# Four stages of a decoder rewritten from a loop over batches to one program over all four batches

**Profile.** The page is one execution under the profiler, slowest core; times in us unless marked ns, Lnnn a source line. Parts: engine busy times, 40 slices in busy tenths (PEclk is TensorE's granted clock), DMA queues, the critical chain, the costliest instruction groups (busy, mean ns, idle before and its releaser), DMA issues. The chain is left out here.

```text
span 6127.4 us, 101046 instructions
## 1 busy us (share of the span) xinstructions
PE 5326.1 (87%) x37850; PEld 3423.5 (56%) x37850; DVE 2843.8 (46%) x5984; ACT 2348.2 (38%) x5264; POOL 1989.6 (32%) x2881
## 2 busy tenths in 40 slices
PE   5787786888676699999999999999998799889998
PEld 3464453433333366666666666666666455567775
DVE  3444351111222266666666566666665666641112
ACT  3353351111211355554555555554553455511110
POOL 1131130000000155655555555555555433220002
PEclk9898888998777799999999999999999899979999
DMA  3000002000010000000000000000000000024553
GB/s 87 0 0 0 0 0 84 0 0 5 10 42 4 19 15 16 16 13 17 16 16 16 17 16 7 16 16 16 16 15 23 28 5 1 1 89 158 176 178 129
DMA packets 150742, 196.79 MB, mean 32 GB/s; under 512 B 36368, under 2 KB 104720, under 8 KB 150288
## 3 DMA queue, kind: packets, MB, share of 16 engines
q1 hardware_dynamic: 116048, 143.59, 7.5%
q10 hardware_dynamic: 29136, 30.54, 1.5%
q0 software_dynamic: 5120, 16.78, 0.8%
HBM read 154.06 MB, written 36.83 MB: 31 GB/s over the span
## 5 line engine op out<-in xcount | busy, mean ns | idle before, releaser
L1640 POOL TENSOR_TENSOR d_KQ<-d_KQ,d_dec 128x256 f32<-128x256 f32 x896 | 603.0, 694 | 614.8 <-PE ps L1169 574.8
L1099 PE MATMUL ps<-d_xT,d_wqkv 128*128 128x512 f32 x1536 | 706.5, 603 | 0.8 <-DVEq L1486 0.8
L1484 DVE SCALAR_TENSOR_TENSOR d_conv<-ps,d_cw,d_conv 128x509 f32<-128x509 f32 (+2 forms) x576 | 431.3, 749 | 60.0 <-issue 27.2
L1099 PEld LDWEIGHTS ps<-d_xT,d_wqkv 128*128 128x128 f32 x1536 | 276.5, 190 | 291.0 <-issue 277.5
L1509 DVE TENSOR_TENSOR d_M<-ps,d_maskf 128x256 f32<-128x256 f32 x448 | 190.7, 426 | 449.5 <-PE ps L1169 445.7
L1677 POOL MEMSET d_M<- 128x1024 f32 x1 | 1.0, 951 | 1193.5 <-POOLq L54 1193.5
L1169 PE MATMUL ps<-d_KQ,d_kS 128*64 128x64 f32 x6656 | 295.2, 231 | 47.2 <-PEq L54 18.4
L1169 PEld LDWEIGHTS ps<-d_KQ,d_kS 128*64 128x64 f32 x6656 | 263.8, 143 | 107.4 <-issue 94.9
L1387 ACT ACTIVATE d_Y<-ps,d_rowm 128x256 f32<-128x256 f32 x256 | 115.8, 476 | 540.9 <-PE ps L1191 540.8
L2481 PE MATMUL ps<-e_xs,e_w 128*112 128x256 f32 x1472 | 321.5, 379 | 0.0
L608 PE MATMUL ps<-g_xT,g_w 128*128 128x512 f32 x704 | 307.5, 599 | 4.2 <-PEq L113 4.2
(11 more groups left out here) (428 smaller groups left out, 11297.8 us busy)
## 6 DMA issues: line engine op xcount, KB each, us to landing
e_w<-in_L_ffn_w SPq DMA_DIRECT2D x46, 896.0 KB, 7.8
e_w<-in_L_ffn_w ACTq DMA_DIRECT2D x23, 896.0 KB, 6.8
d_bdec<-scratch SPq DMA_DIRECT2D x32, 512.0 KB, 4.3
e_xr<-rows_in SPq DMA_DIRECT2D x23, 512.0 KB, 3.9
rows_out<-e_rows SPq DMA_DIRECT2D x23, 512.0 KB, 6.4
rows_in<-zero SPq DMA_DIRECT2D x2, 4096.0 KB, 13.8
g_w<-in_L_attn_W SPq DMA_DIRECT2D x2, 2816.0 KB, 19.7
x<-in_x SPq DMA_DIRECT2D x4, 1024.0 KB, 8.9
```

The costliest lines, as they stand in the source:

```text
L1099: mm = pe.matmul(ps[:, 4 + J % 2, :], wqkv[:, n, k, :], xT[:, k, t:t + L], start=(k == 0), stop=(k == KD - 1))
L1484: dve.scalar_tensor_tensor(out[:, 3 - t:L], src[:, 0:L - 3 + t], cw[:, n, bass.ds(head(u), 1), t], out[:, 3 - t:L], ALU.mult, ALU.add)
L1640: pool.tensor_tensor(kq2[:, i], kq2[:, i], D1.broadcast_to((P, nblk, w)), ALU.mult)
```

**Old kernel.**

| what | us |
|---|---|
| median of 3 runs | 6137.99 (6132.31 to 6145.26) |
| the profiled execution's own time, its span | 6129.24, 6127.4 |
| busy over the span: PE, DVE, ACT, POOL | 5326.1, 2843.8, 2348.2, 1989.6 |
| gated feed-forward: its weights' issue to the next stage's first load | 943.95 to 1509.78 |
| context mixing, to the next stage's first load | 1509.78 to 1716.16 |
| low-rank layer, to the next stage's first load | 1716.16 to 1945.52 |
| head of delta attention, to the first load of its main part | 1945.52 to 2084.07 |
| granted TensorE clock, mean of the span | 0.927 of full speed |

**Reference program.**

```python
# gated feed-forward (end of the first attention block); Hd = 1408
x1 = xn + o @ Wo
xn2 = rmsnorm(x1, ln2_w)
x1 = x1 + silu(xn2 @ W1) * (xn2 @ W3) @ W2
# context mixing
query, key = ctx @ Wq.T + bq, ctx @ Wk.T + bk          # 512 x 128 per batch
attention = softmax(query @ key.T)                     # 512 x 512 per batch
x_m = einsum('bln,bmn->blm', teacher_logits, attention)
# low-rank layer; 32 gates, rank 16
sc = h @ Wr.T;  g = softmax(sc) * top2_mask;  g = g / g.sum()
out = einsum('bts,btsr,srh->bth', g, h @ U, V) * (0.9 + 0.2 * g @ aw)
# head of delta attention: what all 16 heads share
f1, g1, beta = xn @ Wfa, xn @ Wga, sigmoid(xn @ Wb)
```

**Modification.** Each of the four stages becomes one block, in which every engine has one straight program over the four batches, with semaphores that count on and no barrier between batches. The norm and the transposes of batch b + 1 stand ahead of the last products of batch b on PE. The reciprocal square root moves from ScalarE (Ln, Exp) to GpSimd (pow). Weight loads, and the clearing of the table, are issued inside the same block; the feed-forward's first two weights are cut into three groups of columns. Context mixing and the low-rank layer keep their transposes in a ring of two PSUM banks, and their last products in two banks instead of four. The head of delta attention writes the transposed x to its place at once, without the copy by VectorE.

Gated feed-forward:

```diff
+def clear_part(sp, C, part):
+
+    n = 2048 if part < 2 else 23 * 256 - 4096
+    into = C.rows_in[2048 * part:2048 * part + n].rearrange("(p n) (h e) -> p (n h) e", p=P, h=2)
+    sp.dma_start(into, C.zero[:, :].unsqueeze(1).broadcast_to((P, n // 64, D // 2))).then_inc(C.cleared, 16)
...
-        load_all(nc, S, [(w1[:, :, :], rows(W["L0_attn_W1"])), (w3[:, :, :], rows(W["L0_attn_W3"])),
-                         (w2[:, :, :], rows(W["L0_attn_W2"]))], "g_ld")
-        clear_rows(nc, C, 1)
-        with nc.Fori(0, B) as b:
-            Sb.fresh()
-            with nc.Block() as blk:
-                @blk.vector
-                def _(dve):
-                    dve.tensor_copy(xa[:, :, :], o_all[:, bass.ds(TJ * b, TJ), :])
-                    for j in range(TJ):
-                        xj = x[:, bass.ds(TJ * b + j, 1), :]
-                        dve.tensor_tensor(xj, xj, o_all[:, bass.ds(TJ * b + j, 1), :], ALU.add)
-            rmsnorm_T(nc, C, Sb, xa, xT, ln2, "r2")
...
+        GROUPS = [(0, 4), (4, 8), (8, FM)]
+        TURN, SQUARES, SCALE = 6, 1, 4
+
+        def xT_of(b):
+            return xT if b % 2 == 0 else xa
+
+        Sf.fresh()
+        with nc.Block() as blk:
+            @blk.sync
+            def _(sp):
+                for g, (a, z) in enumerate(GROUPS):
+                    own = slice(P * a, P * z)
+                    sp.dma_start(w1[:, :, own], rows(W["L0_attn_W1"])[:, :, own]).then_inc(Sf[f"f_w{g}"], 16)
+                    sp.dma_start(w3[:, :, own], rows(W["L0_attn_W3"])[:, :, own]).then_inc(Sf[f"f_w{g}"], 16)
+                sp.dma_start(w2[:, :, :], rows(W["L0_attn_W2"])).then_inc(Sf["f_w2nd"], 16)
+                clear_part(sp, C, 1)
...
+                turned(0)
+                for b in range(B):
+                    pe.wait_ge(Sf["f_xT"], KD * b + KD)
                     for m in range(FM):
+                        if b == 0 and m in (0, 4, 8):
+                            pe.wait_ge(Sf[f"f_w{m // 4}"], 32)
+                        M = FM * b + m
                         for n, w in ((0, w1), (1, w3)):
-                            if m >= 2:
-                                pe.wait_ge(Sb["m_g" if n else "m_s"], m - 1)
+                            if M >= 2:
+                                pe.wait_ge(Sf["f_g" if n else "f_s"], M - 1)
                             for k in range(KD):
-                                mm = pe.matmul(ps[:, 2 * (m % 2) + n, :], w[:, k, P * m:P * m + P], xT[:, k, :],
+                                mm = pe.matmul(ps[:, 2 * (M % 2) + n, :], w[:, k, P * m:P * m + P], xT_of(b)[:, k, :],
                                                start=(k == 0), stop=(k == KD - 1))
-                            mm.then_inc(Sb["m_h"], 1)
-                    pe.wait_ge(Sb["m_g"], FM)
+                            mm.then_inc(Sf["f_h"], 1)
+                        if m == TURN and b + 1 < B:
+                            turned(b + 1)
+                    if b == 0:
+                        pe.wait_ge(Sf["f_w2nd"], 16)
+                    pe.wait_ge(Sf["f_g"], FM * b + FM)
+                    if b + 1 < B:
+                        pe.wait_ge(Sf["f_xT"], KD * (b + 1) + KD)
                     for j in range(TJ):
                         for m in range(FM):
                             mm = pe.matmul(ps[:, 4 + j, :], hT[:, m, P * j:P * j + P], w2[:, m, :],
                                            start=(m == 0), stop=(m == FM - 1))
-                        mm.then_inc(Sb["m_y"], 1)
-
-                @blk.scalar
-                def _(act):
+                        mm.then_inc(Sf["f_y"], 1)
...
+                def squares(b):
+                    if b >= 1:
+                        act.wait_ge(Sf["f_tr"], KD * b)
+                    for j in range(TJ):
+                        act.activation(C.xr[:, j, :], o_all[:, TJ * b + j, :], ACT.Square, accum_out=C.ss[:, j:j + 1])
+                    act.drain().then_inc(Sf["f_ss"], 1)
+
+                def turned(b):
+                    for k in range(KD):
+                        act.wait_ge(Sf["f_tr"], KD * b + k + 1)
+                        act.activation(xT_of(b)[:, k, :], ps[:, 4 + k, :], ACT.Copy, scale=ln2[:, k:k + 1]
+                                       ).then_inc(Sf["f_xT"], 1)
+
+                squares(0)
+                turned(0)
+                for b in range(B):
                     for m in range(FM):
-                        act.wait_ge(Sb["m_h"], 2 * m + 1)
-                        if m >= 2:
-                            act.wait_ge(Sb["m_g"], m - 1)
-                        act.activation(sl[:, m % 2, :], ps[:, 2 * (m % 2), :], ACT.Silu).then_inc(Sb["m_s"], 1)
-
-                @blk.vector
-                def _(dve):
+                        M = FM * b + m
+                        act.wait_ge(Sf["f_h"], 2 * M + 1)
+                        if M >= 2:
+                            act.wait_ge(Sf["f_g"], M - 1)
+                        act.activation(sl[:, M % 2, :], ps[:, 2 * (M % 2), :], ACT.Silu).then_inc(Sf["f_s"], 1)
+                        if m == SQUARES and b + 1 < B:
+                            squares(b + 1)
+                        if m == TURN + 1 and b + 1 < B:
+                            turned(b + 1)
...
+                        if m == SCALE and b + 1 < B:
+                            scaled(b + 1)
...
+            @blk.gpsimd
+            def _(pool):
+                for b in range(B):
+                    pool.wait_ge(Sf["f_ss"], b + 1)
+                    pool.tensor_scalar(C.rstd[:, :], C.ss[:, :], 1.0 / D, 1e-5, ALU.mult, ALU.add)
+                    pool.drain()
+                    pool.tensor_tensor(C.rstd[:, :], C.rstd[:, :], C.mhalf[:, 0:TJ], ALU.pow).then_inc(Sf["f_rstd"], 1)
+                    cs = slice(TJ * b, TJ * b + TJ)
+                    pool.tensor_tensor(x[:, cs, :], x[:, cs, :], o_all[:, cs, :], ALU.add).then_inc(Sf["f_o"], 1)
```

Context mixing:

```diff
+    ORDER = norm_items(0)
+    for b in range(B):
+        ORDER += (norm_items(b + 1) if b + 1 < B else []) + [("A", b, n) for n in range(TJ)]
+    AT = {i: n for n, i in enumerate(ORDER)}
...
-        with nc.Fori(0, B) as b:
-            Sb.fresh()
-            layernorm_T(nc, C, Sb, b, xT)
...
+                def item(i):
+                    kind, b, n = i
+                    at = AT[i]
+                    bank = ps[:, 4 + at % 2, :]
+                    if at >= 2:
+                        pe.wait_ge(S["m_got"], at - 1)
...
+                for i in norm_items(0):
+                    item(i)
+                scores(0)
+                for b in range(B):
+                    if b + 1 < B:
+                        for i in norm_items(b + 1):
+                            item(i)
...
+                    for n in range(TJ):
+                        item(("A", b, n))
+                    if b + 1 < B:
+                        scores(b + 1)
+                    mix(b)
...
+                ln_stats(dve, C, S, 0)
+                norm(0)
+                ln_stats(dve, C, S, 1)
...
+                    if b + 1 < B:
+                        norm(b + 1)
...
+                    if b >= 1:
+                        add_mixed(b - 1)
+                    if b + 2 < B:
+                        ln_stats(dve, C, S, b + 2)
+                add_mixed(B - 1)
```

Low-rank layer:

```diff
+    ORDER = norm_items(0)
+    for b in range(B):
+        ORDER += (norm_items(b + 1) if b + 1 < B else []) + [("H", b, k) for k in range(KD)]
+    AT = {i: n for n, i in enumerate(ORDER)}
...
+                for i in norm_items(0):
+                    item(i)
+                hidden(0)
+                for b in range(B):
+                    if b + 1 < B:
+                        for i in norm_items(b + 1):
+                            item(i)
+                    for k in range(KD):
+                        item(("H", b, k))
+                    output(b)
+                    if b + 1 < B:
+                        hidden(b + 1)
...
+                act.wait_ge(S["f_aw"], 1)
+                act.activation(aw[:, :], aw[:, :], ACT.Sigmoid).then_inc(S["f_awg"], 1)
+                for i in norm_items(0):
+                    take(i)
+                exps(0)
...
+                for b in range(B):
+                    gating(b)
+                    if b + 1 < B:
+                        norm(b + 1)
+                    gated(b)
+                    if b + 2 < B:
+                        ln_stats(dve, C, S, b + 2)
+                    for j in range(TJ):
+                        dve.wait_ge(S["f_y"], TJ * b + j + 1)
+                        dve.scalar_tensor_tensor(x[:, TJ * b + j, :], ps[:, 4 + j % 2, :], gate[:, j:j + 1],
+                                                 x[:, TJ * b + j, :], ALU.mult, ALU.add).then_inc(S["f_x"], 1)
```

Head of delta attention:

```diff
-            with nc.Fori(0, B) as b:
-                S.fresh()
-                layernorm_T(nc, C, S, b, xTb)
...
-                        for k in range(KD):
-                            dve.tensor_copy(xT[:, k, bass.ds(L * b, L)], xTb[:, k, :])
...
```

(133 more changed lines are left out.)

373 lines of the change are left out of this document (214 added, 159 removed).

**Forecast.** The prediction took the serial order of a batch, not TensorE's work or memory, to bound the four stages. Gains of 80, 70, 60 and 45 us sum to 255 us less: 5885 us, between 5845 and 5940.

**Outcome.** Run time went down by 4.5%.

The changed kernel takes 5862.77 us (median of 4 executions, 5854.18 to 5866.03), the kernel before 6141.12 us in the same comparison; the ratio is 0.9552, with a 95% interval of 0.9539 to 0.9566. The profiled execution took 5863.14 us.

A forecast was written before the change was run, and what follows sets the result against it.

The forecast's parts named there:

- The order as the bound: 944 to 2084 us: norm, transposes and gates leave PE idle, barriers keep the next batch out; 255 us less.
- a wait that PE did not have: Low-rank layer: VectorE's gates were said to hold PE back 15.19 us a batch.
- The clock: Four stages: PE's clock falls with its idleness, to 0.74 to 0.93.
- Feed-forward: Turn of 134 us: norm chain moves under 114 us of matmuls, 3.4 us transposes stay; with start, 80 us less.
- The start: Feed-forward: first matmul waits only for the first column group and the squares, 30 us earlier.
- Context mixing: Turns of 51 us become 28 at full clock; stage takes 135 instead of 206 us, 70 less.
- The fill: Context mixing: about 25 us to fill, besides the turns, within 135 us for the stage.
- its 32 transposes: Context mixing, each turn: 32 transposes of 0.21 us, with 24 products of 0.86 us, make 28 us.
- Low-rank layer: Products with U run beside VectorE's gates, 40 us for 54; with load and table clearing off the path, 60 less.
- The clearing of the table: Low-rank layer: clearing goes off the path together with the load, part of the stage's 60 us less.
- Head of delta attention: Turns of 31 us become 18, near PE's own work, and one load block goes: 45 us less.
- The way it could have ended slower: PE waits for its fourfold straight program, 5 us or more every few dozen matmuls: about 6160 us; slower had chance 0.02.

The follow-up runs named there:

- the serial kernel: Changed kernel with each batch's norm, transposes and first products put back behind the previous batch's last product, in all four stages, loads unchanged: 6019.99 us, ratio 0.9805.

**Why the prediction was right, and which of its steps were not.**

The prediction said that the serial order of a batch bounds the four stages, not PE's work and not memory: between the batches PE waits for norm, transposes and gates, and its clock falls. It summed 255 us less and gave 5885 us; measured were 278 us less and 5862.8 us. The order as the bound was right. The sum is nearer than its terms: three stages gave 5, 17 and 10 us more than their terms and one, the low-rank layer, 14 us less, and that last term rests on a wait that PE did not have.

**The main cause.** The next batch's norm and transposes, and in two stages its first products, now run beside the products of the batch before. With this order alone taken back in all four stages, one block per stage and all loads as in the changed kernel, the kernel took 6020.0 us: 157 of the 278 us. About 144 us of them are the serial order; 13 us are VectorE's scalings, which in that order wait for an addition of GpSimd in every batch of the feed-forward. This order also holds the whole gain from the clock (below). Loads that now run beside the first batch's norm are 43 us: with them alone put ahead of the programs the kernel took 5906.1 us. With both put back it took 6065.6 us, and 71 us remained to the kernel before.

**What the 71 us are.** 17 us are the load of a batch's context, which the kernel before started only behind the last transpose of the same turn: with that alone put back into the serial kernel, it took 6036.7 instead of 6020.0 us. The rest was not isolated by a run. By stage, the kernel with both put back is 17.9 us (feed-forward), 27.3 (context mixing, with these 17), 6.3 (low-rank layer) and 17.0 us (head) shorter than the kernel before. The trace of the kernel before shows what lay between two batches of the feed-forward:

```profile
1238.47 0.69 DVE L636 TENSOR_TENSOR x<-x,ps 128x512 f32 x1 [8.75 <-PE ps L614]
1240.29 1.23 DVE L595 COPY g_xa<-g_o_all 128x2048 f32 x1 [1.13 <-PEq L54]
1241.44 2.49 DVE L598 TENSOR_TENSOR x<-x,g_o_all  x4
1244.19 1.28 ACT L117 ACT_TABLE_LOAD   x1 [47.49 <-PEq L592]
...
1248.10 1.28 ACT L119 ACT_TABLE_LOAD   x1
...
1249.75 1.28 ACT L121 ACT_TABLE_LOAD   x1
...
1257.43 4.96 PE L608 MATMUL ps<-g_xT,g_w 128*128 128x512 f32 x11 [1.14 <-PEq L113]
```

From the start of the last addition to the next batch's first matmul 19.0 us pass, against 11.0 us with serial batches, no barriers and GpSimd's addition held back. Of the 8.0 us, 3.6 are VectorE's copy and its four additions ahead of the squares, which the change dropped or gave to GpSimd; 1.4 are waits at barriers (1.13 and 0.26 us); 1.3 are the table load ahead of ScalarE's squares; and 1.7 are what Ln and Exp with their two table loads took longer than GpSimd's power, which takes 1.02 us. In four batches this is 32 us, of which the collision takes 17 back; the stage shows 17.9.

**Barriers.** They are not the main cost of the loop. Six barriers put back between batches, with the look-ahead kept, cost 6 us (5868.7 us), within the noise, and 7 us in the trace. But the four loops of the kernel before pass 52 barriers, four a turn in the feed-forward and three in each other stage. What all of them cost, with the clearing of the semaphores and the hardware loop, no run shows; it lies within the 54 us of the rest, in which the collision's 17 us are already set against it, and of the feed-forward's 8.0 us a turn it is 1.4. The prediction did not price them apart.

**The clock.** Predicted was that it falls with the idleness; it rose in the four stages from 0.92, 0.78, 0.80 and 0.73 to 0.98, 0.94, 0.85 and 0.87 of full speed. The same PE records took 39 us less there, 804.1 instead of 843.3, and with the serial order put back they took 844.8 us: so this gain comes from the look-ahead. The prediction had it in by taking each product at 0.86 us.

**Feed-forward**, predicted 80 us less, measured 85.2. The turn was put at 114 us of products and 3.4 us of transposes and came out at 116.1 us. The start was put 30 us earlier and came 27.2 us earlier (first gate at 964.0 instead of 991.2 us), although four scalings of VectorE took 5.91 us there, 4.2 more than before, beside GpSimd's addition. The prediction put the first matmul of the kernel before 13 us behind the loaded weights; it stood 19 us behind the end of the load block (968.2 to 987.5 us), with VectorE's copy and additions in between.

**Context mixing**, predicted 70 us less, measured 86.6. Two terms are mis-sized. The fill was put at 25 us: the stage is 119.8 us long, and four turns of 26.1 us leave 15.4 us for fill and drain together. The turn was put at 28 us, 1.9 too many in each of four, because its 32 transposes were put at 0.21 us each; at full clock they took 0.14 us.

**Low-rank layer**, predicted 60 us less, measured 46.4. This is the step that failed, in its wait and in its size. The prediction said that VectorE's gates hold PE back 15.19 us a batch and that now the product with U would run beside them. PE's timeline of the kernel before shows otherwise (the product with U and the transposes behind it in the first batch; the transposes ahead of the second):

```profile
1750.19 15.91 PE L808 MATMUL ps<-f_U,f_xT 128*128 128x512 f32 x32
1766.88 1.97 PE L814 MATMUL ps<-ident,f_hg 128*128 128x128 f32 x16 [0.78 <-DVE f_hg L861]
...
1792.81 3.67 PE L104 MATMUL ps<-ident,f_xn 128*128 128x128 f32 x16 [9.12 <-DVE f_xn L87]
```

The product with U already ran beside the gates, and PE waited 0.78 us for them. The 15.19 us are idle time of ScalarE, which waited for PE to come to these transposes. What PE did wait for is the norm, 9.12 us a batch, and this the look-ahead took away. So the turn came near the 40 us that were said, but not as said: it is PE's own work, busy for 38.27 of 40 us, and not VectorE's gates.

In size, 60 us are what 14 us from each of four batches and some 4 for the load give. The time from one batch's transposed gates to the next fell from 54.3, 54.5 and 51.8 us to 42.2, 39.4 and 34.8, which is 44 us in three turns, but from the first load to the first batch's transposed gates only from 51.4 to 48.7 us. PE's timeline of the changed kernel shows why (the product with U, the transposes and gate scores of batch 1, then the transposes of batch 0's gated product):

```profile
1567.90 16.59 PE L980 MATMUL ps<-f_U,f_xT 128*128 128x512 f32 x32
1584.33 1.04 PE L960 MATMUL ps<-ident,f_xn 128*128 128x128 f32 x8
1585.60 1.15 PE L960 MATMUL ps<-ident,f_xn 128*128 128x128 f32 x8 [0.24 <-ACT f_xT L1015]
1587.51 4.54 PE L970 MATMUL ps<-f_wr,f_xT 128*128 128x32 f32 x32 [0.77 <-ACT f_xT L1015]
1591.86 3.74 PE L964 MATMUL ps<-ident,f_hg 128*128 128x128 f32 x16
```

Looking ahead is not free where PE itself is the next to act: in PE's fixed order the next batch's transposes and scores, 7.5 us, stand between the first batch's product with U and its own transposes, and the first batch, which has none before it, gains nothing for them. The product with U began 10 us earlier (23.6 instead of 34.0 us behind the first load), and most of this was spent there: with the serial order put back, the first batch's transposed gates came at 41.2 us, 7.5 us earlier than in the changed kernel. The clearing of the table, which the prediction took off the path too, had only its issue there.

**Head of delta attention**, predicted 45 us less, measured 55.2. The turns came out at 17.6, 19.3 and 17.6 us where 18 was said. Three turns gave 37 us, about as said. The mis-sized term is what lies outside them, for which the prediction left some 6 us and which gave 18: from the first load to the first projection's eviction 39.8 us became 14.5, as two blocks of loads went and the eviction no longer waits for the other products of its turn, and from the last such eviction to the stage's end 7.2 us became 14.3.

**The way it could have ended slower** was that PE, with four times as many instructions written out, waits for its own program, 5 us or more at every few dozen matmuls. No trace here has such a wait; 255 us over the 2240 PE records of the four stages are one wait of 5 us in every 44 records, so the figure is what it would take to eat the gain. It did not come: PE is busy 115.22 of 116 us in the feed-forward's turn.

**What to carry to other kernels.**

Ask of a loop not what its barriers cost but what they keep apart: put the next turn's preparation under this turn's longest product, and price the gain turn by turn, with one turn less than there are, since the first has nothing to hide under. When work is put ahead on an engine in order, count it against what then stands behind it, most of all in the first turn. Add to the idle time saved the part of the products that ran at a lower clock because of it. And before an idle time is counted as a gain, look whose it is: 15.19 us in front of a row of ScalarE were no wait of PE.

**What the runs showed of the hardware.**

**VectorE and GpSimd collided.** In the changed kernel's first batch the scalings are on the path. Its timeline:

```profile
948.01 4.48 POOL L706 TENSOR_TENSOR x<-x,g_o_all 128x2048 f32<-128x2048 f32 x1
948.05 5.91 DVE L679 TENSOR_SCALAR g_xr<-g_o_all,rstd 128x512 f32<-128x512 f32 x4 [4.94 <-POOL rstd L704]
...
954.02 3.67 PE L615 MATMUL ps<-ident,g_xr 128*128 128x128 f32 x16 [11.76 <-DVE g_xr L679]
```

Over all 16 of these scalings (minimum, median and maximum in ns):

```profile
L679 DVE TENSOR_SCALAR g_xr<-g_o_all,rstd x16: 473/481/4726, 948.1 to 1228.9; 128x512 f32<-128x512 f32 x16
```

The longest scaling took 4726 ns, where the addition is 4.48 us long and began 0.04 us ahead of the four; the median is 481 ns. Only this batch is hit; in the other three the addition is over before the scalings start. With serial batches, where all four are hit, holding the addition back until the scalings are done brought the four from 5.90 to 1.68 us and the kernel from 6020.0 to 6003.6 us. The changed kernel was not run with the addition held; by its first batch an estimate of the gain is 4.2 us. The Trainium skill's page "SBUF — State Buffer", section "Who interferes with whom", states that a `tensor_scalar` in a two-port mode and a GpSimd instruction share a port pair, and that whoever issues first has it for the whole instruction while the other is blocked; the trace agrees, with 4726 ns against 4.48 us.

**PE's clock fell over a wait of 4.6 us.** With serial batches and the load of a batch's context put inside the turn, PE's granted clock had come up to 1.00 at the end of the transposes of context mixing's first batch; then PE waited 4.63 us for the context, and the four records behind the wait ran at 0.50 and took 3.75 us; with the context present the same four ran at 1.00 and took 1.98 us. In the three other batches the wait found the clock at half already: PE had waited 7.3 us for the norm, and the 16 transposes ahead of the load took 3.73 us with and without it. The Trainium skill's page "TensorE: Matmul & The Clock Gate", section "HAM oscillation — how this bites in real kernels", describes a wait for a transfer ahead of each group of products that sends the clock down every time; the trace agrees for the first batch, where the clock was 1.00 ahead of the wait and 0.50 behind it. In time it was not paid here: PE was busy 125.0 us in the stage with the waits and 125.3 us without, and the 17 us that the load cost are the waits.
